# First feed forward of a two-layer gated transformer: codes transposed by DMA in place of TensorE, weight transfers issued by ScalarE, codes of U as 16-bit integers

## What was changed

Seven edits, all in or for the first feed forward.

1. The codes of U of tiles 0 to 12 (`BY_DMA`) and the codes of x of tiles 3 to 15 are transposed by DMAs that SyncE issues (`feed0_turn_hidden`, `feed0_turn_codes`), straight from UB to UQT and from XB to XQT. TensorE's transposes and ScalarE's evictions for them are gone. XB is made one step later, at the place where it was evicted as XQT.
2. The down projection moves from step 4t + 24 to 4t + 25 and, to tile 11, to bank 0; the residual from 4t + 30 to 4t + 31. The rows of x from tile 4 on are transposed into bank 1 and not 0.
3. `shift` writes 16-bit integers (over the first bytes of the same half of U) with a Copy and a scale, without the constant; `whole` becomes a copy from int16 to bf16. Both feed forwards use them.
4. The norm of tiles 5 to 11 goes from VectorE to ScalarE (`feed0_norm_scalar`); GpSimd makes the negated mean times the factor for it, two small operations for each group of four tiles.
5. ScalarE issues the loads of the weights' pieces behind `feed0_abs`, and store and load behind each `feed0_weights`, after a wait for the Sign before; SyncE keeps the first four of each round.
6. The pieces are made at steps from a table (`MADE_AT`), three in four steps between 47 and 67; those of the handover keep their places.
7. Semaphores are renamed or shared so that their number holds; uq0 becomes one for each half (uq00, uq10). In the order below winv and the d_ctx and d_kts names are such shared ones: d_ctx2 and d_ctx3 count XQT by DMA, d_ctx1 and d_kts1 to d_kts3 UQT.

```diff
+BY_DMA = 13
+NORM_ON_SCALAR = 12
-    return 46 + 3 * i // 2
+MADE_AT = (47, 49, 50, 51, 53, 54, 55, 57, 58, 59, 61, 62, 63, 65, 66, 67, 69, 71, 73, 74, 76, 77, 79, 80, 82)
...
+def feed0_turn_codes(e, w, K, F, t):
+    S_ = K.S
+    w.wait_ge(S_["xb0"], t + 1)
+    w.wait_ge(S_["up0"], 4 * t - 4)
+    e.dma_start(F.xqt[:, t % 2, :].rearrange("p (k n) -> p k n", k=4), F.xb[:, t % 2, :], transpose=True).then_inc(S_[f"d_xq{t % 2}"].sem, 16)
+def feed0_turn_hidden(e, w, K, F, t, h):
+    S_ = K.S
+    w.wait_ge(S_[f"uq{h}0"], t + 1)
+    w.wait_ge(S_["dn0"], t - 1)
+    e.dma_start(F.uqt[:, t % 2, 8 * h:8 * h + 8, :], F.ub[:, t % 2, 1024 * h:1024 * h + 1024], transpose=True).then_inc(S_[f"d_uq{h}{t % 2}"].sem, 16)
...
+    for i in range(4):
+        first_load(i)
+    for step in range(16, 84):
+        t = (step - 21) // 4
+        if step % 4 == 1 and 0 <= t < BY_DMA:
+            feed0_turn_hidden(e, w, K, F, t, 0)
+        t = (step - 6) // 4
+        if step % 4 == 2 and 3 <= t < NT:
+            feed0_turn_codes(e, w, K, F, t)
+        t = (step - 22) // 4
+        if step % 4 == 2 and 0 <= t < BY_DMA:
+            feed0_turn_hidden(e, w, K, F, t, 1)
+        if 36 <= step < 40:
+            second_load(step - 36)
...
 def feed0_down(e, w, K, F, t):
-    w.wait_ge(S_["uqt0"], 2 * t + 2)
-    w.wait_ge(*F.held[1])
+    z = 0 if t < BY_DMA - 1 else 1
+    if t < BY_DMA:
+        w.wait_ge(S_[f"d_uq0{t % 2}"], 16 * (t // 2 + 1))
+        w.wait_ge(S_[f"d_uq1{t % 2}"], 16 * (t // 2 + 1))
+    else:
+        w.wait_ge(S_["uqt0"], 2 * (t - BY_DMA) + 2)
+    w.wait_ge(*F.held[z])
...
+def rows_bank(t):
+    return 0 if t < 4 else 1
 def feed0_rows(e, w, K, F, t):
-    w.wait_ge(S_["xn0"], t + 1)
+    z = rows_bank(t)
+    if t < 5:
+        w.wait_ge(S_["xn0"], t + 1)
+    elif t < NORM_ON_SCALAR:
+        w.wait_ge(S_["xa0"], t - 4)
...
 def feed0_weights(e, w, K, F, i):
+    if i:
+        w.wait_ge(S_["aout"], i)
+        e.dma_start(piece(K.wscr, i - 1), F.awb[:, (i - 1) % 2]).then_inc(S_[f"d_ws{(i - 1) % 2}"].sem, 16)
+        if i + 3 < 24:
+            e.dma_start(F.aw[:, slot(i + 3)], piece(K.wff1, i + 3)).then_inc(S_[f"d_aw{(i + 3) % 4}"].sem, 16)
...
 def feed0_abs(e, w, K, F, i):
+    if 0 < i < 21:
+        w.wait_ge(S_["aabs"], i)
+        e.dma_start(F.aw[:, slot(i + 3)], piece(K.wff1, i + 3)).then_inc(S_[f"d_aw{(i + 3) % 4}"].sem, 16)
...
+def codes(F, t, h):
+    return F.u[:, t % F.ru, :].bitcast(I16)[:, 2048 * h:2048 * h + 1024]
 def shift(e, w, K, F, t, h):
-    e.activation(F.u[:, t % F.ru, c], F.u[:, t % F.ru, c], ACT.Identity, bias=K.magic[:], scale=F.sc[:, t, 5:6]).then_inc(S_[f"um{o}"].sem, 1)
+    e.activation(codes(F, t, h), F.u[:, t % F.ru, c], ACT.Copy, scale=F.sc[:, t, 5:6]).then_inc(S_[f"um{o}"].sem, 1)
+def feed0_norm_scalar(e, w, K, F, t):
+    S_ = K.S
+    w.wait_ge(S_["nb0"], t // 4)
+    w.wait_ge(S_["xtr0"], t - 1)
+    e.activation(F.xn[:, t % 2, :], K.X[:, t, :], ACT.Identity, bias=F.nm.b[:, t:t + 1], scale=F.nm.r[:, t:t + 1]).then_inc(S_["xa0"].sem, 1)
 def whole(e, w, K, F, t, h):
-    e.tensor_scalar(F.ub[:, t % 2, c], F.u[:, t % F.ru, c], -MAGIC, None, ALU.add).then_inc(S_[f"uq{o}"].sem, 1)
+    e.tensor_copy(F.ub[:, t % 2, c], codes(F, t, h)).then_inc(S_["uq1" if o else f"uq{h}0"].sem, 1)
```

More of the change, by code:

```diff
@@ L14 @@
 I32 = mybir.dt.int32
+I16 = mybir.dt.int16
 I16 = mybir.dt.int16
@@ L1119, in feed0_tensor @@
         t = (step - 6) // 4
-        if step % 4 == 2 and 0 <= t < NT:
+        if step % 4 == 2 and 0 <= t < 3:
             feed0_numbers(e, w, K, F, t)
@@ L1130, in feed0_tensor @@
             feed0_rows(e, w, K, F, t)
-        t = (step - 24) // 4
-        if step % 4 == 0 and 0 <= t < NT:
+        t = (step - 25) // 4
+        if step % 4 == 1 and 0 <= t < NT:
             feed0_down(e, w, K, F, t)
@@ L1244, in feed0_scalar @@
         t = (step - 6) // 4
-        if step % 4 == 2 and 0 <= t < NT:
+        if step % 4 == 2 and 0 <= t < 3:
             feed0_codes(e, w, K, F, t)
+        if step % 4 == 2 and 3 <= t < NT:
+            feed0_whole(e, w, K, F, t)
         t = (step - 20) // 4
@@ L1249, in feed0_scalar @@
             shift(e, w, K, F, t, 0)
+        t = (step - 21) // 4
+        if step % 4 == 1 and 0 <= t < NT:
+            shift(e, w, K, F, t, 1)
         for i in range(25):
-            if made_at(i) == step:
+            if MADE_AT[i] == step:
                 feed0_weights(e, w, K, F, i)
-        t = (step - 5) // 4
-        if step % 4 == 1 and 0 <= t < NT:
-            feed0_whole(e, w, K, F, t)
         x = step - 8
@@ L1258, in feed0_scalar @@
             feed0_silu(e, w, K, F, x)
-        t = (step - 23) // 4
-        if step % 4 == 3 and 0 <= t < NT:
-            feed0_columns(e, w, K, F, t, 1)
         t = (step - 3) // 4
@@ L1264, in feed0_scalar @@
             feed0_scaled(e, w, K, F, t)
+        t = (step + 1) // 4
+        if step % 4 == 3 and 5 <= t < NORM_ON_SCALAR:
+            feed0_norm_scalar(e, w, K, F, t)
         t = step // 4
@@ L1397, in feed0_vector @@
         t = step // 4
-        if step % 4 == 0 and t < NT:
+        if step % 4 == 0 and NORM_ON_SCALAR <= t < NT:
             feed0_norm(e, w, K, F, t)
@@ L1408, in feed0_vector @@
             add_up(e, w, K, F, t, 1)
-        t = (step - 30) // 4
-        if step % 4 == 2 and 0 <= t < NT:
+        t = (step - 31) // 4
+        if step % 4 == 3 and 0 <= t < NT:
             residual(e, w, dc, K, F, t)
```

123 lines of the change are left out of this document (71 added, 52 removed).

## The computation

```python
x = x + tanh(g_xattn[0]) * L0_xattn(ctx_512, layernorm(x), ...)
x = x + tanh(g_ffn[0])   * L0_ffn(layernorm(x), ...)
x = x + tanh(g_xattn[1]) * L1_xattn(layernorm(x), ctx_512, ...)
x = x + tanh(g_ffn[1])   * L1_ffn(layernorm(x), ...)
```

```python
def h_bitlinear(x, w):
    xq = act_quant(fwht(x))      # per token: round(x * 127 / max|x|), 8-bit codes
    wq = weight_quant(w)         # clip(round(w / mean|w|), -1, 1)
    return einsum('bsh,oh->bso', xq, wq)
gate = h_bitlinear(hidden, w_gate)        # 512 -> 2048
up = h_bitlinear(hidden, w_up)            # 512 -> 2048
return h_bitlinear(silu(gate) * up, w_down)   # 2048 -> 512
```

## Where the time went without the edit

| | |
|---|---|
| median of 3 runs | 1764.33 us (1762.89 to 1769.09) |
| the profiled execution | 1766.85 us, span 1765.0 us, mean granted TensorE clock 0.989 |
| PE busy | 1685.7 us (96%) |
| DVE busy | 1536.6 us (87%) |
| ACT busy | 1023.6 us (58%) |
| POOL busy | 822.6 us (47%) |
| q1, the queue of SyncE's and ScalarE's transfers | 120704 packets, 171.75 MB, 33.7% of 16 engines |
| chain that ended last | PE 59%, DVE 8%, rest small |

### Profiler output for the unedited kernel

One profiled execution on the slowest core, in us unless ns is written; L12 is line 12 of the kernel. 1 busy time (PEld: TensorE's weight loads), 2 busy tenths in 40 slices (PEclk: granted clock), 3 DMA queues, 4 the chain that ended last, 5 costly groups with the idle time before them and its releaser, 6 DMA issues.

```text
span 1765.0 us, 28374 instructions
## 1 busy us (share of the span) xinstructions
PE 1685.7 (96%) x9953; PEld 1184.2 (67%) x10004; DVE 1536.6 (87%) x2989; ACT 1023.6 (58%) x1806; POOL 822.6 (47%) x850
## 2 busy tenths in 40 slices
PE   8797899999997899999999899999999999999998
PEld 5576766666665666666666577777787787874443
DVE  7988989999999899999999887777777778879996
ACT  6688778869998121111111566666666566646664
POOL 3000022131230577666666776666666666666120
PEclk9999999999999999999999999999999999999999
DMA  8655023202443124222323632222322322233444
GB/s 326 242 194 186 25 79 126 76 34 78 115 123 122 55 80 113 78 74 68 102 66 77 182 96 77 78 80 75 94 72 68 92 66 69 57 104 85 94 88 105
DMA packets 123389, 177.56 MB, mean 101 GB/s; under 512 B 51056, under 2 KB 77936, under 8 KB 120048
## 3 DMA queue, kind: packets, MB, share of 16 engines
q1 hardware_dynamic: 120704, 171.75, 33.7%
q10 hardware_dynamic: 2544, 4.00, 0.7%
HBM read 110.83 MB, written 37.75 MB: 84 GB/s over the span
## 4 chain that ended last, share of the span: by engine, by line
PE 59%; DVE 8%; issue 1%; ACT 1%; POOL 1%; DMA 0%; SPq 0%; ACTq 0%; DVEq 0%
PE ps L2391 6%; PE ps L2380 5%; PE ps L1950 4%; PE ps L2449 4%; PE ps L2496 3%; PE ps L2498 3%; PE ps L2497 3%; PE ps L2451 3%; PE ps L2450 3%; PE ps L1905 3%; PE ps L1514 3%; PE ps L1532 3%; PE ps L1506 3%; PE ps L1907 2%; PE ps L1906 2%; PE ps L1928 2%
## 5 line engine op out<-in xcount | busy, mean ns | idle before, releaser
L2419 POOL TENSOR_SCALAR E<-E,ri 128x512 f32<-128x512 f32 x256 | 396.9, 1570 | 188.2 <-DVE ri L2414 188.2
L2189 POOL TENSOR_TENSOR R<-R,R 128x512 f32<-128x512 f32 x128 | 162.5, 1292 | 144.9 <-DVE R L2130 144.9
L2400 ACT ACTIVATE E<-ps,nm 128x512 f32<-128x512 f32 x256 | 175.3, 691 | 80.1 <-DVE nm L2407 80.1
L2514 ACT ACTIVATE TH<-ps 128x512 fp32r<-128x512 f32 x256 | 140.1, 601 | 135.1 <-PE ps L2391 135.1
L2565 DVE TENSOR_TENSOR TL<-ps,TH 128x512 fp32r<-128x512 f32 x256 | 165.2, 685 | 27.1 <-ACT TH L2514 25.7
L2009 ACT ACTIVATE KH<-ps 128x512 fp32r<-128x512 f32 x64 | 38.3, 598 | 243.3 <-PE ps L1930 233.8
L2407 DVE TENSOR_REDUCE nm<-ps 128x1 f32<-128x512 f32 x256 | 162.3, 678 | 9.4 <-PE ps L2380 9.4
L1453 POOL TENSOR_SCALAR sc<-sc,gs 128x1 f32<-128x1 f32 x32 | 14.5, 454 | 318.9 <-DVE sc L1322 318.9
L2391 PE MATMUL ps<-CST,E 128*128 128x128 f32 x1024 | 134.2, 273 | 3.2 <-POOL E L2419 1.7
L2391 PEld LDWEIGHTS ps<-CST,E 128*128 128x128 f32 x1024 | 119.0, 140 | 24.2 <-POOL E L2419 4.7
L1313 DVE SCALAR_TENSOR_TENSOR U<-fTH,sc,ps 128x512 f32<-128x512 f32 x128 | 95.0, 744 | 20.6 <-PE ps L1514 13.0
(11 more groups left out here) (265 smaller groups left out, 4626.7 us busy)
## 6 DMA issues: line engine op xcount, KB each, us to landing
wr<-in_wff SPq DMA_DIRECT2D x24, 1024.0 KB, 5.5
aw<-in_wff SPq DMA_DIRECT2D x48, 512.0 KB, 4.1
scratch<-QS SPq DMA_DIRECT2D x128, 128.0 KB, 2.4
KS<-KP SPq DMA_DIRECT2D x64, 256.0 KB, 3.5
QR<-scratch SPq DMA_DIRECT2D x64, 256.0 KB, 3.8
keys<-KST SPq DMA_DIRECT2D x32, 256.0 KB, 2.7
KR<-keys SPq DMA_DIRECT2D x30, 256.0 KB, 3.8
wscr<-awb SPq DMA_DIRECT2D x24, 256.0 KB, 2.3
```

The costliest lines, as they stand in the source:

```text
L2189: e.tensor_tensor(Q.r1[:, z, c, :], Q.r1[:, z, c, :], ask_r2(Q, n)[:, c, :], ALU.add).then_inc(S_["radd"].sem, 1)
L2400: e.activation(A.e[:, x % EB, :], K.PS[x % 4][:], ACT.Exp, bias=A.nm[:, c], accum_out=A.sm[:, c]).then_inc(S_["exp"].sem, 1)
L2419: e.tensor_scalar(A.e[:, x % EB, :], A.e[:, x % EB, :], A.ri[:, x % 8:x % 8 + 1], None, ALU.mult).then_inc(K.S["pl"].sem, 1)
```

## Forecast, written ahead of the run

VectorE's list was taken to bound the first feed forward, TensorE's almost as long; 6.5 + 2.8 + 2.0 + 0.75 and 0.3 at the end made 12.35 us off the 1764.33 median: 1752.0 us, range 1745 to 1764.

## Timing with the edit

The kernel now needs 0.72% less time.

The changed kernel takes 1752.36 us (median of 4 runs, 1749.75 to 1754.87), the kernel before 1765.03 (4 runs, 1762.89 to 1769.09): a ratio of 0.9928, 95% interval 0.9911 to 0.9944, or 12.7 us less. The forecast was 1752.0.

The account below looks back on a forecast made before the run.

Parts of the forecast that it names:

- What bounds the stage: First feed forward: lasts as long as VectorE's list, TensorE's almost equal beside it; 19.05 us a tile, TensorE's falling to 17.92.
- The codes: VectorE's last pass over U becomes an int16 to bf16 copy: 0.25 us less each, 6.5 us from 283 to 524 us.
- case (b): The int16 copy is no cheaper than the pass it replaces (0.60 us): 1759.4 us, chance 0.13.
- The end: Last tile's codes at the very end, where shift, copy and DMA stand in a row: 0.3 us gained.
- The norm: Norm moved from VectorE to ScalarE: 0.46 us each in tiles 6 to 11, 2.8 us gained.
- Silu: VectorE's waits for ScalarE's silu before the product of gate and up: 2 of the 2.8 us gone.
- The issues on ScalarE: DMA issues for the weights' pieces run beside ScalarE's scaling of 1.25 us and cost nothing.
- Case (c): ScalarE's DMA issues are not hidden, raising it to 18.8 us a tile: 1759.6 us, chance 0.13.
- The bank: Rows of x in bank 1: TensorE's transposes have 1.2 us of room, 0.5 after a norm; nothing lost.
- The handover: From 520 to 540 us: three more of U's copies lie whole on the chain through VectorE; 0.75 us gained.
- The transposes in time: Transposes by DMA land before their readers: x's codes 2.5 us after issue, leaving 5.0 us before gate.
- Case (d): x's transposed codes come late beside weight loads; slower from 9.1 us between XB and gate, 1781 us at 10.5; chance 0.12.

Follow-up runs that it names:

- e1: Kernel before with one part of the change alone, the codes of U as 16-bit integers: 1764.06 us.
- e5: Changed kernel with each transposing transfer of x's codes made twice, one after the other, gate waiting for the second: 1766.55 us.
- e2: Changed kernel with the codes of U as float32 again, the rest of the change kept: 1760.6 us.
- e3: Changed kernel with the norm of tiles 5 to 11 on VectorE again: 1757.23 us.
- e4: Changed kernel with the weights' loads and stores issued by SyncE again instead of ScalarE: 1752.56 us.
- e10: Changed kernel with piece 22 of the weights made earlier on ScalarE, between the two copies of tile 15's codes: 1749.76 us.
- e6: Changed kernel with each transposing transfer of x's codes made three times in a row: 1811.87 us.
- e8: Changed kernel with the norm of tiles 12 to 15 on ScalarE too: 1752.25 us.

## Review

### Why the prediction was right, and where its steps were not

*What bounds the stage.* Right that both lists are nearly full, wrong in which one leads. The prediction let the stage last as long as VectorE's list, with TensorE's beside it; by e1 TensorE's 19.26 us a tile set the pace, and VectorE's 19.11 ran up to it. It put TensorE's tile after the change at 19.05 - 1.13 = 17.92 us, and e5 shows that TensorE can do a tile in 17.9 (17.89 and 17.96 behind a late one). The start was too low and the saving too small, and the two errors cancel: luck, on which the claim rested that TensorE does not cut the gain. What the runs add is that either part alone is worth little (e1 1.4, e2 4.9 us) and that the two need each other. What the transposes by DMA are worth by themselves no run shows, since e2 has them together with the norm and the issues.

*The codes.* Right in size. The copy takes 0.418 us, and the next instruction starts 0.34 after it: taken was 0.43 and 0.35. e2 puts the term at 8.2 us with the handover and the end, against the 7.4 (6.5 + 0.75 + 0.15) that case (b) would have left out; case (b) falls. The end was undersized: 0.3 taken, about 1.3 measured for the codes, since the start of the second feed forward, which the prediction passed over, gains 0.75 as well.

*The norm.* Undersized: 2.8 us taken for six norms; e3 has seven, 3.2 us, and 4.3 us in all in the stage. Of the other 1.1 us 0.65 is the wait behind the stretch of low clock, which may belong to that execution. The periods were right, 18.12 and 18.58 us (18.1 and 18.55 predicted), but the tiles were not: the long ones are gate_up's tiles 8 to 11, not those after 11, because a norm is made three and a half tiles ahead of its gate_up.

*Silu.* 1.6 us of the 2.8 are gone, 2.0 taken. The reason given was ScalarE's shorter list. In e1 the waits for silu come once VectorE has come close behind TensorE, so TensorE's shorter list can have as much part in it; no run takes the two apart.

*The issues on ScalarE.* Right: nothing (e4). Case (c) falls.

*The bank.* Right: no wait of TensorE's transposes of rows between 283 and 514 us.

*The handover.* 0.75 us was booked as a gain, and this is the wrong sign: the lead goes from 11.8 to 11.4 there. The last paragraph of the prediction named the reason without a price: the last store of weights. VectorE waited 1.8 us for it before and 2.1 after, and e10 gets it back by moving one line.

*The transposes in time.* Right in outcome, wrong in its numbers, and this is the step nearest to a miss. The landing was taken from the second feed forward, 2.5 us; beside the loads it is 4.2 to 4.7. The room was put at 5.0 us after a landing of 2.5; it is 4.0, in the slow tiles 2.2, and in tile 4 nothing. Case (d) took 7.5 us from XB to the gate matmuls as free, 0.6 more to spare, and one for one from there, with 9.1 us in each tile as the point of no gain. In e5 the delay was 8.2 to 9.3 us in tiles 3 to 6, 9.1 and 8.2 in tiles 11 and 12 and under 7.5 in the rest. By that rule this costs 4.6 us; measured are 14.2. Free are 6.4 us and not 7.5, and 0.2 is to spare and not 0.6: 9.3 us make tile 6 longer by 2.7. With these two the same delays would cost 15 us, near the 14.2, and the point of no gain is 7.6 us (an estimate: 6.4 + 0.2 + 12.35 / 12). So the case was real and nearer than it was put, and in one tile the changed kernel has no room left before it waits. Whether 0.12 was a fair chance no run can say. The figure of the Trainium skill in VectorE: DVE Perf Modes, "The three transpose paths", 1309 ns for one block by DMA, can't be multiplied by the number of blocks: four blocks land in 2.4 us and eight in 3.1, as the earlier trace rows had it.

*The sum.* 12.35 was predicted and 12.7 measured, and part of that closeness is luck. By the overlay the stage gives 12.3 (12.05 predicted): up to 540 us 12.8 where 11.3 were taken, too low by 1.5, and in the handover -0.5 where 0.75 was taken, too high by 1.2. The end gives 1.6 for 0.3. Together that is 13.9 us, 1.2 more than the medians say but inside their interval (9.9 to 15.7); the 1.3 at 980 us belongs to the execution.

### What to carry to other kernels

Where two engines are both near 100% in a stage, price an edit for the pair: one list shortened alone gave 1.4 and 4.9 us, both gave 13. Which of them leads is read from the distances from tile to tile of each, and not from the busy shares or a mean over the stage. Take a transfer's time from a stretch with the same traffic beside it, and its room as well; a figure from a quiet stretch hid half of the delay here. Before you make the leading engine faster in a handover, look for what it will wait for next: here one store at the end of another engine's list, and one moved line, were worth 1.8 us by the lead, a seventh of the whole change.

### What the runs showed of the hardware

A transposing transfer of four blocks (XQT, 128x512 in 16 bits) lands in 2.4 us without a load beside it, in 4.2 to 5.1 from 300 to 345 us beside loads of 512 KB, and in up to 5.6 beside the second pass (e5); one of eight (UQT) in 3.1 (345 to 430 us) and 4.6 beside the second pass (430 to 512 us, single ones up to 7.8). The issue holds the queue for 1.19 us (XQT) and for 1.28 (UQT, up to 1.9). Behind a wait of TensorE of 2.1 us (e3) and of 4.5 us (e6) its granted clock was at the lower level for some 3.4 us; in e5, with waits of up to 2.8 us before 345 us, it stayed at the upper one there.

With the transposing transfers the mean share of the DMA engines went from 0.27 to 0.54 in the stretch and the bytes only from 83 to 128 GB/s.

The same code between 960 and 1000 us moved the lead by between -1.0 and +2.7 us, and the granted clock of TensorE in that window orders them; before, the change, e8 and e10:

```profile
960.00:1000.00 40.00, 33.64 (x156) 18.36 (x155) 32.33 (x59) 15.44 (x34) 27.55 (x20) 0.91 0.63 184
```

```profile
960.00:1000.00 40.00, 33.74 (x182) 20.28 (x182) 32.98 (x67) 22.86 (x55) 30.53 (x21) 0.96 0.64 193
```

```profile
960.00:1000.00 40.00, 35.04 (x178) 21.14 (x180) 30.76 (x63) 22.63 (x52) 29.62 (x21) 0.87 0.59 172
```

```profile
960.00:1000.00 40.00, 35.44 (x200) 22.42 (x200) 34.17 (x72) 26.25 (x61) 32.28 (x23) 1.00 0.56 165
```

Against before at 0.91, e8 at 0.87 lost 1.0 us there, the change at 0.96 gained 1.3 and e10 at 1.00 gained 2.7. A span of one execution thus carries some 2 us that say nothing of an edit; the lead at a place just behind the edit carries less of it, though the handovers of e3 and e4 have stretches of low clock of their own. That the clock is the cause there is read from these rows, not tried.
